# Layernorms that subtract only the mean, with the deviation's factor applied later, in an eight-core decoder kernel

## Chip, cores and metric

The kernel runs on the 8 cores of one Trainium2 chip. Each core computes 2 of the 16 sequences, and no core waits for another. The metric is the device time in microseconds of the slowest core.

## What is computed

Two decoder layers over x (16 sequences of 64 tokens, width 256). Each layer has three blocks and each block reads a layernorm of the running sum x. In the kernel the six blocks are called A to F.

```python
x = x + attn16(layernorm(x))            # A: 16 heads of width 16, with biases
x = x + xattn32(layernorm(x), ctx)      # B: 32 heads of width 8, rotary, keys and values from ctx
x = x + mix_ffn(layernorm(x))           # C: router (softmax, top 4 of 128), 8 units of 128, shared part
x = x + attn16w(layernorm(x))           # D: 16 heads of width 128
x = x + xattn16(layernorm(x), ctx, mask)# E: 16 heads of width 128, 8 key heads from ctx, masked keys
x = x + moe(layernorm(x))               # F: sigmoid gate, 4 of 16 experts, plus a shared expert
# layernorm(x) = (x - mean) / sqrt(var + 1e-5), no gain, no bias
# C and F: silu(h @ Wg) * (h @ Wu) @ Wd; in F each expert's product is weighted by its gate
```

## The kernel before

Each core holds 128 tokens on the 128 partitions. The program is written engine by engine: every engine runs its own list in the order of the text, and semaphores tie the lists together. Nothing is reordered by a compiler. The running sum `y` is PSUM bank 1, columns 0 to 255 (L296). The weights come in through DMAs of the SP queue (L365), in an order of their own.

A layernorm (L1260 to L1272) runs on VectorE, except for one step. VectorE takes the statistics of `y` (L1264, L1265), writes the variance (L1266), subtracts the mean from all 256 columns (L1268) and waits for `rstd_done`. GpSimd computes `rstd`, the power -0.5 of the variance (L1167). VectorE then multiplies two chunks of 128 columns by `rstd` (L1272). TensorE transposes each chunk as it is ready (L440). VectorE copies the first to SBUF and ScalarE the second (`nT`; in F the rounded `f_n_hi`, L1523), and the first products of the block follow.

In A to C ScalarE copies `y` to `x` (`keep_input`, L888) and TensorE brings it back into bank 1 with an identity product (`residual`, L410) ahead of the block's own products. In D, E and F ScalarE writes a rounded `x_hi`, VectorE the rest `x_lo` (L1287), and two identity products bring them back.

What TensorE does around the layernorms is written out by hand. In B it is `keys_e(0)`, `values_e(0)`, the transposes; in C `unit_e(0)`, `values_e(1)`, the transposes; in E `values_by_wo_e(4)`, `values_by_wo_e(5)`, the transposes. In F it is `keep_busy(6)`, six products of zeros that nobody reads, then the transposes. Work of E that depends on ctx only is thus spread over B, C and D.

E has four groups of heads. For each, `scores_e` waits for the bank (`e_wo_out`, a ScalarE copy that frees it), puts the mask in with one product and adds eight score products (L763 to L766). VectorE subtracts the maximum (L1499, L1500), ScalarE takes the exponential (L1090), VectorE normalises (L1506 to L1508), TensorE transposes (L774) and multiplies.

F has nine blocks of hidden units. Each block's weights are split into a rounded part, by ScalarE (`round_hidden`, L934), and a rest (`hidden_rest`, L355). The rests of blocks 0 to 2 are made by GpSimd ahead of F, those of blocks 3 to 8 by VectorE in three parts (704, 352 and 352 columns). TensorE computes block b's gate products and then its up products, and between them block b-3's way down (`down_f`, which ends on `f_g_lo`, the rest made by `gated_lo`, L1572) and block b-2's transposes (L844). VectorE first works out the experts' weights `comb` (L1549 to L1565). Its order after that is, in short:

```python
for b in range(BLOCKS_F):
    if b >= 3: gated_lo(b - 3)
    if b + 2 < BLOCKS_F: hidden_rest(ve, b + 2, 0)       # only if not on GpSimd
    if b >= 2: gated(b - 1)
    if b + 2 < BLOCKS_F: hidden_rest of parts 1 and 2
```

`gated(b)` (L1541) multiplies the silu of the gate by the up product and `comb`. ScalarE's silu of block b (L1140) waits for `gated(b - 2)`.

Of the kernel before, what the change touches and what calls it, by code (L numbers as in the profile page):

```python
# [15 lines left out]
F32R = mybir.dt.float32r  # L16
# [114 lines left out]
BUSY_START, BUSY, FILL_A = 9, 6, 2  # L131
# [11 lines left out]
def decoder(nc, A, out):  # L143
    ctx = ExitStack()
    with ctx:
# [13 lines left out]
        x_hi, x_lo, ident_r = sb("x_hi", [P, D], F32R), sb("x_lo", [P, D], F32R), sb("ident_r", [P, P], F32R)  # L159
# [202 lines left out]
        def _(sp):  # L362
# [28 lines left out]
            sp.wait_ge(x_kept, 9)  # L391
# [5 lines left out]
        def _(pe):  # L397
# [12 lines left out]
            def residual(blk, first=True):  # L410

                if blk < 2:
                    pe.wait_ge(pool_x, blk + 1)
                    mm(y, ident[:], x[:], first, False)
                elif blk == 2:
                    pe.wait_ge(x_kept, 2)
                    mm(y, ident[:], x[:], first, False)
                else:
                    pe.wait_ge(x_kept, 2 * blk - 2)
                    mm(y, ident_r[:], x_hi[:], first, False)  # L420
                    mm(y, ident_r[:], x_lo[:], False, False)

            def output(n, c, hi, lo, last, first=False):

                w_h, w_l = split_hi(n)[:, c, :], split_lo(n)[:, c, :]
                mm(y, hi, w_h, first, False)
# [139 lines left out]
            pe.wait_ge(bk_scaled, 2)  # L566
            values_e(0)
            normed_transposes(1)
# [29 lines left out]
            unit_e(0)  # L598
            values_e(1)
            normed_transposes(2)  # L600
# [74 lines left out]
            def output_d(g, heads=range(GROUP)):  # L675
                pe.wait_ge(w_hi_done, SPLIT_D + g + 1)
                for h in heads:
# [3 lines left out]
                    last = output(SPLIT_D + g, h, d_v_hi[:, g % 2, h], d_v_lo[:, g % 2, h], final, g == 0 and h == 0)  # L681
# [59 lines left out]
            residual(3, False)  # L741
# [8 lines left out]
            values_by_wo_e(4)  # L750
            values_by_wo_e(5)
            normed_transposes(4)

            def scores_e(g):

                if g == 0:
                    pe.wait_ge(mask_done, 1)
                    pe.wait_ge(nT0_done, 5)
                    pe.wait_ge(nT1_done, 5)
                else:  # L760
# [24 lines left out]

            for g in range(GROUPS_E):
                scores_e(g)
            residual(4)
# [76 lines left out]
            for b in range(BLOCKS_F):  # L865
# [3 lines left out]
                if b == 2:  # L869
                    residual(5)  # L870
# [13 lines left out]
        def _(act):  # L884
# [3 lines left out]
            def keep_input(blk):  # L888

                act.wait_ge(normed_done, KC * (blk + 1))  # L890
                copy(x[:] if blk < 3 else x_hi[:], y).then_inc(x_kept, 1)

            def normed_T(blk):
                act.wait_ge(ln_tr, KC * (blk + 1))
                copy(nT[:, 1, :], ps[:, 7, 0:P]).then_inc(nT1_done, 1)
                if blk:
                    keep_input(blk)
# [8 lines left out]
            def keys_e(i):  # L906

                act.wait_ge(e_keys, i + 1)
                copy(e_k[:, i * GROUP:(i + 1) * GROUP, :].rearrange("p h n -> p (h n)"), ps[:, KEYS_E_BANKS[i], :]).then_inc(e_keys_out, 1)
# [82 lines left out]
            narrow_values(HB, 5)  # L992
            keys_e(0)
            values_e(0)
            normed_T(1)
# [26 lines left out]
            copy(logits[:, 0:E_MIX], ps[:, 2, 0:E_MIX]).then_inc(c_router_out, 1)  # L1022
# [3 lines left out]
            act.activation(sh_silu[:], ps[:, 3, 0:256], ACT.Silu).then_inc(c_shsilu, 1)  # L1026
# [3 lines left out]
            act.activation(c_silu[:, 0, :], ps[:, 4, :], ACT.Silu).then_inc(c_silued, 1)  # L1030
            act.wait_ge(c_gate, 2)
            act.activation(c_silu[:, 1, :], ps[:, 5, :], ACT.Silu).then_inc(c_silued, 1)
# [48 lines left out]
            for kv in range(2, 6):  # L1081
# [3 lines left out]
            normed_T(4)  # L1085

            def exp_e(g):
                act.wait_ge(e_sub, g + 1)
                scores = ps[:, SCORES_E[g], 0:GROUP * S]
# [610 lines left out]
```

## Time and profile before

| | |
|---|---|
| median of 3 runs | 153.57 us (153.27 to 153.73) |
| the profiled execution | 154.02 us |
| its slowest core (core 7), first to last instruction | 152.2 us |
| the other cores | 148.6 to 150.9 us (core 0: 150.1 us) |
| TensorE busy on core 7 | 138.5 us, 91% of the span |
| VectorE, ScalarE, GpSimd busy | 94.3, 79.1, 61.4 us |
| DMA | 29.61 MB, over by about 107 us |

The profiled execution is 1.8 us longer than its slowest core's span, which is what lies around the span. All rows below without another word are of core 7. In a line of the timeline the first number is the start and the second the busy time, in us; "x2" is a count; the bracket says how long the engine had been idle before and what ended that.

### The profile page before, as it was taken

Reading aid. Unit: us, or ns where it says so; the run is one execution under the profiler, and the core shown is the slowest. Engines: PE = TensorE matmul, PEld = TensorE weight load, DVE = VectorE, ACT = ScalarE, POOL = GpSimd, SP = SyncE. Lnnn points to the kernel's source line nnn. Section 1 sums busy time; section 2 is a strip of 40 time slices with the busy share of each in tenths; the row PEclk is TensorE's granted clock in tenths of the full one; section 3 lists DMA queues with packets and bytes.
Section 4 is the critical chain, followed back from the end, with each engine's and each line's share of the span. In section 5 each row is a group of like instructions: output and inputs, shape, how many; then the busy total and the mean of one; then the engine's idle time right before and its main releaser. Section 6 shows DMA issues by size and latency. Waiting matters only on the chain.

```text
span 152.2 us, 3036 instructions; the slowest of 8 cores (148.6 to 152.2 us)
## 1 busy us (share of the span) xinstructions
PE 138.5 (91%) x1102; PEld 114.4 (75%) x1102; DVE 94.3 (62%) x262; ACT 79.1 (52%) x159; POOL 61.4 (40%) x88
## 2 busy tenths in 40 slices
PE   6699999789899979999999999989997965999993
PEld 2286878467688869999998887645546965999992
DVE  1547755972578562547377487449735799998251
ACT  3043729785572256663324524144873956886450
POOL 4501154998442013495070610196441050726330
PEclk9999999999999999999999999999999999999999
DMA  6899999999999879989999916992000000000000
GB/s 80 206 291 324 329 314 248 289 318 319 336 312 325 311 204 313 334 290 325 345 338 289 369 41 190 229 370 96 0 0 0 0 0 0 4 2 0 0 4 34
DMA packets 6062, 29.61 MB, mean 195 GB/s; under 512 B 928, under 2 KB 1440, under 8 KB 4640
## 3 DMA queue, kind: packets, MB, share of 16 engines
q1 hardware_dynamic: 6048, 29.42, 62.5%
q8 instruction: 9, 0.15, 0.4%
q14 instruction: 5, 0.04, 0.1%
HBM read 29.29 MB, written 0.13 MB: 193 GB/s over the span
## 4 chain that ended last, share of the span: by engine, by line
PE 70%; DVE 16%; ACT 4%; DMA 3%; issue 3%; POOL 1%; SPq 0%; POOLq 0%; DVEq 0%; ACTq 0%
PE ps L399 64%; DMA w_own<-in_w_a_q 3%; DVE f_parts L355 3%; DVE e L1294 2%; DVE smax L1293 2%; PE ps L844 2%; POOL rstd L1167 1%; DVE stats L1264 1%; PE ps L440 1%; PE ps L493 1%; PE ps L774 1%; ACT L1140 1%; ACT eT L886 1%; DVE normed L1272 1%; DVE nT L1282 1%
## 5 line engine op out<-in xcount | busy, mean ns | idle before, releaser
L1184 POOL TENSOR_TENSOR w_lo<-w_mid,w_hi 128x256 fp32r<-128x256 f32 x31 | 25.2, 814 | 37.3 <-ACT w_hi L886 29.5
L399 PE MATMUL ps<-nT,w_mid 128*128 128x128 f32 x192 | 22.9, 276 | 0.3 <-DVE nT L1282 0.3
L399 PEld LDWEIGHTS ps<-nT,w_mid 128*128 128x128 f32 x192 | 22.0, 192 | 0.9 <-issue 0.8
L399 PE MATMUL ps<-f_parts,f_n_hi 128*128 128x352 f32 x72 | 16.7, 333 | 0.3 <-DVE f_n_hi L1523 0.3
L355 DVE TENSOR_TENSOR f_parts<-w_mid,f_parts 128x352 fp32r<-128x352 f32 (+1 forms) x18 | 12.6, 701 | 0.6 <-ACT f_parts L886 0.3
L886 ACT ACTIVATE f_parts<-w_mid 128x704 fp32r<-128x704 f32 x16 | 12.5, 790 | 0.0
L1167 POOL TENSOR_TENSOR rstd<-var,minus_half 128x1 f32<-128x1 f32 x6 | 3.3, 553 | 22.7 <-DVE var L1266 22.7
L399 PEld LDWEIGHTS ps<-f_parts,f_n_hi 128*128 128x128 f32 x72 | 11.9, 188 | 0.4 <-issue 0.4
L1184 POOL TENSOR_TENSOR w_lo<-w_low,w_hi 128x256 fp32r<-128x256 f32 x12 | 9.0, 746 | 1.1 <-ACT w_hi L886 0.2
L886 ACT ACTIVATE w_hi<-w_mid 128x512 fp32r<-128x512 f32 (+2 forms) x12 | 9.0, 754 | 0.0
L399 PE MATMUL ps<-f_parts,f_n_lo 128*128 128x352 f32 x36 | 8.8, 326 | 0.0
L355 POOL TENSOR_TENSOR f_parts<-w_mid,f_parts 128x352 fp32r<-128x352 f32 (+1 forms) x6 | 7.1, 1179 | 4.2 <-ACT f_parts L886 3.2
L886 ACT ACTIVATE e_vo<-ps 128x512 f32<-128x512 f32 x8 | 4.8, 596 | 7.3 <-PE ps L399 7.3
L399 PE MATMUL ps<-w_low,e_vT 128*64 128x256 f32 x64 | 8.4, 389 | 0.0
L1471 DVE COPY dk<-ps 128x512 f32<-128x512 f32 x4 | 2.8, 692 | 7.5 <-PE ps L399 7.5
L399 PE MATMUL ps<-busy 128*128 128x512 bf16 x17 | 6.1, 513 | 1.3 <-DVE busy L1320 1.3
L1264 DVE BATCH_NORM_STATS2 stats<-ps 128x6 f32<-128x256 f32 x5 | 2.2, 433 | 7.5 <-PE ps L399 7.5
L1572 DVE TENSOR_TENSOR f_g_lo<-ps,f_g_hi 128x256 fp32r<-128x256 f32 (+1 forms) x9 | 3.6, 395 | 5.1 <-ACT f_g_hi L886 4.8
L1140 ACT ACTIVATE f_silu<-ps 128x352 f32<-128x352 f32 x9 | 4.2, 465 | 4.8 <-PE ps L399 2.6
L399 PEld LDWEIGHTS ps<-f_parts,f_n_lo 128*128 128x128 f32 x36 | 6.3, 188 | 0.2 <-DVE f_n_lo L1529 0.2
L399 PE MATMUL ps<-w_hi,f_g_lo 128*128 128x256 f32 x16 | 3.5, 288 | 2.9 <-DVE f_g_lo L1572 2.9
L1541 DVE SCALAR_TENSOR_TENSOR f_g<-f_silu,comb,ps 128x176 f32<-128x176 f32 x16 | 5.6, 394 | 0.2
(268 smaller groups left out, 339.1 us busy)
## 6 DMA issues: line engine op xcount, KB each, us to landing
w_mid<-in_w_d SPq DMA_DIRECT2D x4, 2048.0 KB, 27.9
w_mid<-in_w_f SPq DMA_DIRECT2D x7, 1088.0 KB, 11.1
w_low<-in_w_e SPq DMA_DIRECT2D x4, 512.0 KB, 12.2
w_low<-in_w_c_g SPq DMA_DIRECT2D x2, 512.0 KB, 14.5
w_low<-in_w_c_u SPq DMA_DIRECT2D x2, 512.0 KB, 16.4
w_mid<-in_w_e_g SPq DMA_DIRECT2D x2, 512.0 KB, 18.3
w_low<-in_w_e_g SPq DMA_DIRECT2D x2, 512.0 KB, 6.0
w_own<-in_w_f SPq DMA_DIRECT2D x1, 960.0 KB, 34.4
```

The costliest lines, as they stand in the source:

```text
L355: engine.tensor_tensor(f_lo(b, lo, hi), w(f"f{b}", lo, hi), f_hi(b, lo, hi), ALU.subtract).then_inc(done, 1)
L399: return pe.matmul(o, lhsT, rhs, start=start, stop=stop, skip_group_check=True)
L844: last = pe.transpose(ps[:, 6 + b % 2, i * T:(i + 1) * T], f_g[:, c * P:(c + 1) * P], ident[:])
L886: return act.activation(dst, src, ACT.Copy)
L1140: act.activation(f_silu[:, b % 2, :], ps[:, 2 + b % 2, 0:WIDE_F], ACT.Silu).then_inc(f_silued, 1)
L1167: pool.tensor_tensor(rstd[:], var[:], minus_half[:], ALU.pow).then_inc(rstd_done, 1)
L1184: pool.tensor_tensor(split_lo(n)[:, c], split_src(n)[:, c], split_hi(n)[:, c], ALU.subtract).then_inc(w_lo_done, 1)
L1264: small(ve.bn_stats(stats[:], src))
L1293: small(ve.tensor_reduce(smax[:, n, :].rearrange("p (t v) -> p t v", t=tiles), s3, AX_X, ALU.max))
L1294: ve.tensor_tensor(e[:, n, :].rearrange("p (t v k) -> p t v k", t=tiles, k=S), s3, bcast(smax[:, n, :].rearrange("p (t v) -> p t v", t=til ...
L1541: last = ve.scalar_tensor_tensor(out=f_g[:, at:at + HID_F], in0=f_silu[:, b % 2, units], scalar=comb[:, expert:expert + 1], in1=bank[:, un ...
L1572: ve.tensor_tensor(f_g_lo[:, b % 2, 0:n - T], ps[:, 6 + b % 2, T:n], f_g_hi[:, b % 2, 0:n - T], ALU.subtract).then_inc(f_glo, 1)
```

## The change

A list `CENTERED` names the layernorms of B, C, E and F. They subtract the mean in two chunks of 128 columns, straight from PSUM, and return: no wait for `rstd`, no multiplication. The factor comes in later: as the `scale` of ScalarE's exponential (B, E), of the router's logits, of every silu (C, F) and of the gate's sigmoid, and on VectorE in `sh`, `coef`, the first `f_g` and `comb`. The constants 8 to the power -0.5 and 128 to the power -0.5, which were those scales, go into `mask_b` and into the copy of E's keys. D's layernorm is as before.

`y` stays in bank 1 from C on: `x_hi`, `x_lo`, `ident_r`, their ScalarE and VectorE instructions and the six identity products of D, E and F are gone. The transposes of B, C and E move ahead of one piece of TensorE's other work, and ScalarE's list follows. `keep_busy` in F runs four products rather than six. E's four mask products come before all scores. In F, VectorE runs `gated(1)` at once after `comb`, each `hidden_rest` one block later than before, and ahead of `gated_lo`.

```diff
-BUSY_START, BUSY, FILL_A = 9, 6, 2
+BUSY_START, BUSY, FILL_A = 9, 4, 2
+CENTERED = (1, 2, 4, 5)
...
             pe.wait_ge(bk_scaled, 2)
+            normed_transposes(1)
             values_e(0)
-            normed_transposes(1)
...
             unit_e(0)
+            normed_transposes(2)
             values_e(1)
-            normed_transposes(2)
...
             values_by_wo_e(2)
-            residual(3, False)
             column_sums_d(GROUPS_D - 1)
...
             values_by_wo_e(4)
+            normed_transposes(4)
             values_by_wo_e(5)
-            normed_transposes(4)
...
                 if g == 0:
-                    pe.wait_ge(mask_done, 1)
                     pe.wait_ge(nT0_done, 5)
                     pe.wait_ge(nT1_done, 5)
-                else:
-                    pe.wait_ge(e_wo_out, (0, 3, 4, 6)[g])
                 pe.wait_ge(e_unit_out, 2 * (g + 1))
-                mm(ps[:, SCORES_E[g], 0:GROUP * S], same_seq_r[:], mask_r[:].unsqueeze(1).to_broadcast([P, GROUP, S]), True, False)
...
+            pe.wait_ge(mask_done, 1)
+            for g in range(GROUPS_E):
+                if g:
+                    pe.wait_ge(e_wo_out, (0, 3, 4, 6)[g])
+                mm(ps[:, SCORES_E[g], 0:GROUP * S], same_seq_r[:], mask_r[:].unsqueeze(1).to_broadcast([P, GROUP, S]), True, False)
             for g in range(GROUPS_E):
                 scores_e(g)
-            residual(4)
...
-                if b == 2:
-                    residual(5)
...
-                act.activation(e[:, n, :], e[:, n, :], ACT.Exp, scale=float(h.width) ** -0.5).then_inc(z["exp"], 1)
+                if h is HB and n == 0:
+                    act.wait_ge(rstd_done, 2)
+                act.activation(e[:, n, :], e[:, n, :], ACT.Exp, scale=float(h.width) ** -0.5 if h is HA else rstd[:]).then_inc(z["exp"], 1)
...
             narrow_values(HB, 5)
+            normed_T(1)
             keys_e(0)
             values_e(0)
-            normed_T(1)
+            keep_input(1)
...
-            act.activation(c_silu[:, 0, :], ps[:, 4, :], ACT.Silu).then_inc(c_silued, 1)
+            act.activation(c_silu[:, 0, :], ps[:, 4, :], ACT.Silu, scale=rstd[:]).then_inc(c_silued, 1)
...
-            for kv in range(2, 6):
+            for kv in range(2, 5):
                 values_by_wo_e(kv)
             normed_T(4)
+            values_by_wo_e(5)
...
-            keep_input(5)
             act.wait_ge(f_gate, 1)
-            act.activation(g_score[:], ps[:, 0, 2 * P:2 * P + E_MOE], ACT.Sigmoid).then_inc(f_sig, 1)
+            act.wait_ge(rstd_done, 6)
+            act.activation(g_score[:], ps[:, 0, 2 * P:2 * P + E_MOE], ACT.Sigmoid, scale=rstd[:]).then_inc(f_sig, 1)
...
+                if blk in CENTERED:
+                    for k in range(KC):
+                        cols = slice(k * P, (k + 1) * P)
+                        ve.tensor_scalar(normed[:, cols], src[:, cols], mean_var[:, 0:1], None, ALU.subtract).then_inc(normed_done, 1)
+                    return
...
-            rest_of_input(3)
...
                 if b == 0:
-                    ve.tensor_tensor(f_g[:, 0:SHARED_F], f_silu[:, 0, :], bank, ALU.mult).then_inc(f_gated, 1)
+                    ve.wait_ge(rstd_done, 6)
+                    ve.scalar_tensor_tensor(out=f_g[:, 0:SHARED_F], in0=f_silu[:, 0, :], scalar=rstd[:], in1=bank, op0=ALU.mult,
+                                            op1=ALU.mult).then_inc(f_gated, 1)
...
-            ve.tensor_scalar(comb[:], g_pick[:], g_rec[:], None, ALU.mult).then_inc(f_comb, 1)
+            ve.tensor_scalar(comb[:], g_pick[:], g_rec[:], rstd[:], ALU.mult, ALU.mult).then_inc(f_comb, 1)
...
-            for b in range(BLOCKS_F):
+            gated(1)
+            for b in range(2, BLOCKS_F):
+                if b + 1 < BLOCKS_F and not REST_ON_POOL[b + 1][0]:
+                    hidden_rest(ve, b + 1, 0)
                 if b >= 3:
                     gated_lo(b - 3)
-                if b + 2 < BLOCKS_F and not REST_ON_POOL[b + 2][0]:
-                    hidden_rest(ve, b + 2, 0)
-                if b >= 2:
                     gated(b - 1)
-                if b + 2 < BLOCKS_F:
+                if b + 1 < BLOCKS_F:
                     for part in (1, 2):
-                        if not REST_ON_POOL[b + 2][part]:
-                            hidden_rest(ve, b + 2, part)
+                        if not REST_ON_POOL[b + 1][part]:
+                            hidden_rest(ve, b + 1, part)
```

## Rows read from the trace of the kernel before

**Rows 1.** Windows: span, busy PE, PEld, DVE, ACT, POOL, granted clock, DMA, GB/s

```profile
96.92:99.99 3.07, 2.36 (x18) 1.26 (x19) 1.93 (x7) 1.73 (x5) 1.42 (x2) 1.00 0.95 227
99.99:105.62 5.63, 5.63 (x38) 3.00 (x39) 4.03 (x11) 1.76 (x5) 4.97 (x5) 1.00 0.64 258
115.72:127.31 11.59, 8.70 (x54) 8.29 (x54) 9.46 (x30) 8.27 (x18) 2.35 (x2) 1.00 0.00 0
127.31:149.70 22.39, 22.31 (x151) 21.66 (x151) 15.41 (x35) 13.62 (x33) 9.75 (x11) 1.00 0.01 2
```

**Rows 2.** Timeline, layernorm of F: VectorE, GpSimd and TensorE

```profile
112.82 1.47 PE L399 MATMUL ps<-busy 128*128 128x512 bf16 x6
112.94 0.43 DVE L1264 BATCH_NORM_STATS2 stats<-ps 128x6 f32<-128x256 f32 x1 [2.81 <-PE ps L399]
113.69 0.47 DVE L1268 TENSOR_SCALAR normed<-ps,mean_var 128x256 f32<-128x256 f32 x1
114.57 0.48 DVE L1272 TENSOR_SCALAR normed<-normed,rstd 128x128 f32<-128x128 f32 x2 [0.41 <-POOL rstd L1167]
114.91 0.52 PE L440 MATMUL ps<-ident,normed 128*128 128x128 f32 x2 [0.62 <-DVE normed L1272]
```

**Rows 3.** Groups by form: VectorE and ScalarE instructions that bound the new ones

```profile
L1347 DVE TENSOR_SCALAR qT<-ps,w_own 128x128 f32<-128x128 f32 x2 | 0.7, 347 | 0.5 <-PE ps L399 0.5
L886 ACT ACTIVATE nT<-ps 128x128 f32<-128x128 f32 x7 | 1.9, 275 | 6.6 <-PE ps L440 6.5
L975 ACT ACTIVATE k_var_a<-ps,k_bias,w_own 128x128 f32<-128x128 f32 x2 | 0.8, 454 | 1.2 <-PE ps L399 1.2
```

**Rows 4.** Timeline, TensorE at the layernorms of B and C

```profile
24.70 0.62 PE L399 MATMUL ps<-nT,w_low 128*128 128x128 f32 x3 [0.28 <-DVE nT L1282]
38.54 1.06 PE L399 MATMUL ps<-w_own,w_mid 128*128 128x128 f32 x8
40.63 0.68 PE L399 MATMUL ps<-w_low,nT 128*128 128x128 f32 x4 [0.28 <-DVE nT L1282]
```

**Rows 5.** Timeline, E: the copy that frees a bank, masks, scores, transposes, VectorE

```profile
98.81 0.60 ACT L886 ACTIVATE e_vo<-ps 128x512 f32<-128x512 f32 x1 [0.27 <-PE ps L399]
99.99 0.36 PE L399 MATMUL ps<-mask_r,same_seq_r 128*128 128x256 f32 x1 [0.57 <-ACT nT L886]
100.28 1.08 PE L399 MATMUL ps<-e_g_early,nT 128*64 128x256 f32 x8
105.62 0.38 PE L774 MATMUL ps<-ident,e_p 128*128 128x128 f32 x2
102.74 0.42 DVE L1499 TENSOR_REDUCE e_max<-ps 128x4 f32<-128x256 f32 x1 [0.44 <-PE ps L399]
```

**Rows 6.** Timeline, F from the gate to the end of TensorE's wait

```profile
119.49 0.52 DVE L1536 TENSOR_TENSOR f_g<-f_silu,ps 128x352 f32<-128x352 f32 x1 [0.41 <-ACT f_silu L1140]
121.42 3.78 DVE L355 TENSOR_TENSOR f_parts<-w_mid,f_parts 128x704 fp32r<-128x704 f32 x4
121.47 2.42 POOL L1184 TENSOR_TENSOR w_lo<-w_mid,w_hi 128x256 fp32r<-128x256 f32 x2 [6.22 <-DVE comb L1565]
125.23 0.71 DVE L1541 SCALAR_TENSOR_TENSOR f_g<-f_silu,comb,ps 128x176 f32<-128x176 f32 x2
125.86 1.08 DVE L355 TENSOR_TENSOR f_parts<-w_mid,f_parts 128x352 fp32r<-128x352 f32 x2
126.97 0.29 DVE L1572 TENSOR_TENSOR f_g_lo<-ps,f_g_hi 128x128 fp32r<-128x128 f32 x1
127.18 0.88 DVE L355 TENSOR_TENSOR f_parts<-w_mid,f_parts 128x704 fp32r<-128x704 f32 x1
127.31 0.39 PE L399 MATMUL ps<-w_hi,f_g_lo 128*128 128x256 f32 x1 [2.89 <-DVE f_g_lo L1572]
```

**Rows 7.** Core 0: start of F's layernorm, and windows after the same wait

```profile
109.21 0.43 DVE L1264 BATCH_NORM_STATS2 stats<-ps 128x6 f32<-128x256 f32 x1 [2.81 <-PE ps L399]
124.00:128.40 4.40, 4.40 (x20) 4.22 (x19) 4.02 (x9) 2.84 (x6) 2.36 (x2) 0.61 0.00 0
```

More of the change, by code:

```diff
@@ L390, in _ @@
                 load(f"f{b}")
[L391 removed]
+            sp.wait_ge(x_kept, 3)
             sp.dma_start(out, x[:]).then_inc(stored, 16)
@@ L408, in model_width, with residual, output @@
                 return last
-            def residual(blk, first=True):
+            def residual(blk):
                 if blk < 2:
                     pe.wait_ge(pool_x, blk + 1)
-                    mm(y, ident[:], x[:], first, False)
-                elif blk == 2:
+                else:
                     pe.wait_ge(x_kept, 2)
-                    mm(y, ident[:], x[:], first, False)
-                else:
[L419 to L423, printed above, removed]
+                mm(y, ident[:], x[:], True, False)
+            def output(n, c, hi, lo, last):
                 w_h, w_l = split_hi(n)[:, c, :], split_lo(n)[:, c, :]
-                mm(y, hi, w_h, first, False)
+                mm(y, hi, w_h, False, False)
                 mm(y, lo, w_h, False, False)
@@ L680, in output_d @@
                     final = g == GROUPS_D - 1 and h == GROUP - 1
-                    last = output(SPLIT_D + g, h, d_v_hi[:, g % 2, h], d_v_lo[:, g % 2, h], final, g == 0 and h == 0)
+                    last = output(SPLIT_D + g, h, d_v_hi[:, g % 2, h], d_v_lo[:, g % 2, h], final)
                 if heads[-1] == GROUP - 1:
@@ L890, in keep_input @@
                 act.wait_ge(normed_done, KC * (blk + 1))
-                copy(x[:] if blk < 3 else x_hi[:], y).then_inc(x_kept, 1)
+                copy(x[:], y).then_inc(x_kept, 1)
             def normed_T(blk):
@@ L1021, in _ @@
             act.wait_ge(c_logit, 1)
-            copy(logits[:, 0:E_MIX], ps[:, 2, 0:E_MIX]).then_inc(c_router_out, 1)
+            act.wait_ge(rstd_done, 3)
+            act.activation(logits[:, 0:E_MIX], ps[:, 2, 0:E_MIX], ACT.Copy, scale=rstd[:]).then_inc(c_router_out, 1)
             act.wait_ge(c_sub, 1)
@@ L1025, in _ @@
             act.wait_ge(c_sh, 1)
-            act.activation(sh_silu[:], ps[:, 3, 0:256], ACT.Silu).then_inc(c_shsilu, 1)
+            act.activation(sh_silu[:], ps[:, 3, 0:256], ACT.Silu, scale=rstd[:]).then_inc(c_shsilu, 1)
             act.wait_ge(c_pickT, 1)
@@ L1080, in _ @@
             round_hidden(1, 1)
-            for kv in range(2, 6):
+            for kv in range(2, 5):
                 values_by_wo_e(kv)
             normed_T(4)
+            values_by_wo_e(5)
             def exp_e(g):
                 act.wait_ge(e_sub, g + 1)
+                if g == 0:
+                    act.wait_ge(rstd_done, 5)
                 scores = ps[:, SCORES_E[g], 0:GROUP * S]
-                act.activation(scores, scores, ACT.Exp, scale=float(P) ** -0.5).then_inc(e_exp, 1)
+                act.activation(scores, scores, ACT.Exp, scale=rstd[:]).then_inc(e_exp, 1)
             def probs_e(g):
@@ L1410, in _ @@
             ve.wait_ge(c_shsilu, 1)
-            ve.tensor_tensor(sh[:], sh_silu[:], ps[:, 3, 256:512], ALU.mult).then_inc(c_shm, 1)
+            ve.wait_ge(rstd_done, 3)
+            ve.scalar_tensor_tensor(out=sh[:], in0=sh_silu[:], scalar=rstd[:], in1=ps[:, 3, 256:512], op0=ALU.mult, op1=ALU.mult).then_inc(c_shm, 1)
             def units(n, half, bank, lo, hi):
@@ L1425, in _ @@
             ve.wait_ge(c_coef, 1)
-            small(ve.tensor_scalar(coef[:], ps[:, 2, 0:K_MIX], z_rec[:], None, ALU.mult))
+            small(ve.tensor_scalar(coef[:], ps[:, 2, 0:K_MIX], z_rec[:], rstd[:], ALU.mult, ALU.mult))
             small(ve.tensor_scalar(basis[:], units_of(0), coef[:, 0:1], None, ALU.mult))
@@ L1657, in _const @@
         "mask_a": np.stack([(p // HA.width) % HA.variants == v for v in range(HA.variants)], axis=1).astype(np.float32),
-        "mask_b": np.stack([(p // HB.width) % HB.variants == v for v in range(HB.variants)], axis=1).astype(np.float32),
+        "mask_b": np.stack([(p // HB.width) % HB.variants == v for v in range(HB.variants)], axis=1) * np.float32(HB.width ** -0.5),
         "pos": i["fside_BxSx2_0"][own].reshape(T, 2), "freqs": np.tile(freqs.reshape(1, -1), (T, 1)),
```

17 lines of the change are left out of this document (4 added, 13 removed).

## The prediction, made before the changed kernel ran

> **What bounds the kernel now.** I read the cores first, then the chain that ended last, then windows cut at its turns. The chain is TensorE for most of the span, with VectorE and GpSimd in it at the layernorms. The windows say where TensorE is short of work. In the stretch of E's layernorm it is busy 2.36 of 3.07 us, and after it, in E's heads, all the time. From F's first products to the end of its one long wait it is busy 8.70 of 11.59 us, and from there to the end 22.31 of 22.39 us [rows 1]. So time comes back in two ways only: by ending TensorE's waits sooner, or by taking products from it where it is full.
>
> **The layernorm itself.** In F the subtraction starts at 113.69, the second of the two later steps waits for GpSimd's `rstd`, and the transposes start at 114.91 [rows 2]. After the change the first half is ready one 128-column step after 113.69. A VectorE step of this kind with a pointer operand from PSUM takes 0.35 us [rows 3]; bounds are the 0.47 us of the whole 256 columns [rows 2] and 0.24 us, half of that. With 0.04 us to TensorE the transposes start at 114.08, which is 0.83 us sooner (0.71 to 0.94). Four filler products take 4/6 of 1.47 us, to about 113.8, so they don't stand in the way. F gains 0.83 us, since nothing else was late there: TensorE sat idle for 0.62 us [rows 2].
>
> In B and C TensorE had other work in that time. The transposes now come ahead of four or eight of the short products, and the engine waits for the halves instead. In C: it is free at 38.54 [rows 4], the halves are ready at about 38.96 and 39.34, so it runs the transposes from 39.00 and 39.38, `values_e(1)` for 0.97 us to about 40.46, and the router's products start then, not at 40.63 [rows 4]. Gain 0.2 us, with a little from the rest `nT_lo`, which is then no longer late. In B the same sum gives 24.5 for 24.70 [rows 4], 0.2 us. Bounds 0.1 to 0.3 each: the work that was cover before is now behind, so most of the 0.83 us falls on nothing.
>
> **What the later factor costs.** Waits for `rstd_done` stand in ScalarE's list ahead of B's first exponential, the router's copy, E's first exponential and the sigmoid. GpSimd finishes 0.9 us or less after the subtraction starts, and the first user comes over 2 us later, so they cost nothing; if GpSimd were late, all of ScalarE's list would queue behind. A pointer operand is new on six kinds of instruction. The trace has ScalarE at 275 ns for 128 columns without one and 454 ns with two [rows 3], so about 0.09 us each. On the path lie B's last exponential (0.09 us), the sigmoid and the first silu of F, and then `f_g` as a three-operand form (0.52 us now [rows 6], plus some 0.07 us) and `comb` (0.06 us): 0.31 us before `comb` in F. Bounds 0 and 0.5 us. Elsewhere (C's silus, E's exponentials) TensorE is busy and hides it. The Trainium skill, "ScalarE: Activation LUTs", section "What ACT_TABLE_LOAD costs", puts a pointer operand at about 93 ns; no row of this trace has a silu or exponential with one.
>
> **E.** TensorE loses four mask products and two identity products between 99.99 and 105.62. A mask delays what follows by 0.29 us [rows 5]; eight score products take 0.97 us. But the fourth mask waits for the bank that ScalarE's copy of `values_by_wo_e(5)` frees, and this work is now behind the transposes: transposes at 98.06 and 98.44, the four-group products 98.56 to 99.6, the copy (0.60 us, as at 98.81 [rows 5]) to 100.2, the fourth mask, then scores from 100.51. That is 0.2 us later than the 100.28 of before: the layernorm's gain is gone and a little more. Scores end at 100.51 + 4 x 0.97 = 104.39. The probabilities of group 0 are ready at 104.5, as VectorE's second group starts at 102.57 for 102.74 [rows 5] and it is full from there. So the transposes start at 104.6, 1.0 us before 105.62 [rows 5]; later VectorE and ScalarE keep up to within 0.1 us. Gain in E 0.92 us. Bounds: 0.3 us if VectorE's chain (0.17 us sooner) sets the pace, 1.3 us if the bank's wait is covered. The identity products of D and F (two each) stand just ahead of waits for VectorE and are worth 0.
>
> **F, VectorE's order.** Now: `comb` is done at 121.38, four rests take 3.78 us, `gated(1)` from 125.23, two rests, `gated_lo(0)` from 126.97, and TensorE starts again at 127.31 after 2.89 us idle [rows 6]. `gated_lo(0)` ends 5.89 us after `comb`. After the change stand ahead of it `gated(1)` (0.63 us to the next start), three rests of block 3 and one of block 4; the two small rests of block 4 are behind. Without GpSimd beside them the big rests take 0.88 us and two small ones 1.08 us [rows 6]; the four of before took 3.78 us, 0.94 us more than 2 x 0.88 + 1.08, while GpSimd ran two of its own. Sum: 0.04 + 0.63 + 3.78 + 0.30, about 4.75 us with all of that excess, 4.3 with half. I take 4.6: a gain of 1.29 us (1.12 to 1.6). The first rest of block 3 comes 0.63 us later than before and holds TensorE some 0.3 us, inside a wait that is still 1.7 us long. From there on VectorE needs 0.9 + 0.4 + 0.6 + 1.1 = 3.0 us a block against TensorE's 3.4, so the end of the kernel keeps its 22.39 us [rows 1].
>
> At this place a rule is weighed. The rows have a big rest unharmed and the small ones slowed while GpSimd runs [rows 6]. The Trainium skill, "SBUF — State Buffer", section "Who interferes with whom", says that a VectorE instruction with two SBUF inputs and a GpSimd one that reads SBUF exclude each other, and that one with a single SBUF input does not. By it `gated(1)`, one of whose inputs is in PSUM, would let GpSimd run its first product beside it, the rests would lose only one product's time, and the wait would end 0.3 us sooner than I say.
>
> **Sum.** 0.20 + 0.20 - 0.09 + 0.92 + 0.83 - 0.31 + 1.29 = 3.04 us. The profiled execution was 154.02 us (152.2 us of span, 1.8 us around it), so its counterpart is 151.0 us; the median is 0.45 us below that execution, so I predict 150.5 us. The bounds one by one give 1.7 to 4.5 us; not all lean one way, so this case spans 149.2 to 151.6 us.
>
> **The clock.** Core 7 kept the full granted clock. Core 0 had the same wait, and afterwards a mean of 0.61 over 4.40 us, a fall to 1.2 GHz [rows 7]; from the start of F's layernorm to its end it took 150.1 - 109.21 = 40.9 us, core 7 152.2 - 112.94 = 39.3 [rows 2]. A fall costs 1.6 us. Core 7 is last because its first stage was late, so its gain counts; in another execution the last core may be one with a fall.
>
> **Rivals.**
> 1. VectorE sets E's pace (gain 0.3 us for 0.92), and in F GpSimd's rests and the later block-3 rest take back half of the order's gain. For: VectorE is nearly full in both. Against: the sums above. 153.57 - 3.04 + 0.62 + 0.64 = 151.8 us.
> 2. The slowest core had a fall before and has none now, as its wait in F is 1.1 us shorter: 150.5 - 1.6 = 148.9 us. For: four cores of eight showed it there. Against: the slowest one didn't.
> 3. The fillers removed matter: with four of six products the clock falls at F's layernorm and stays at 1.2 GHz while the first blocks run. 8.70 us of full-clock products stand between 115.72 and 127.31 [rows 1], all before the wait; at half clock they take 8.7 us more, of which the 1.7 us wait hides that much: 150.5 + 7.0 = 157.5 us, slower. It decides from the point where the low stretch adds 3.04 + 0.46 us past the 1.7 us of cover, that is over 5 us of such products. Against: the idle time before the transposes shrinks too, and the falls seen come after longer idle times, and last about 4 us.
> 4. The change doesn't do what it says: halves read from PSUM start no sooner, as TensorE waits for something else (ScalarE's copies, a bank), and new waits for banks in E eat the masks' gain; only pointer costs and some of the order in F remain. 153.2 us or so, no change.
>
> **How the numbers follow.** Forecast 0.63, rival 1 0.18, rival 2 0.09, rival 3 0.04, rival 4 0.06. The range 148.9 to 152.0 takes in the first case's bounds and rivals 1 and 2. About 0.3% (0.46 us) is what a measurement of this kernel can tell from no change. Faster by more: 0.91. Within it: 0.04. Slower: 0.05, rival 3 and a little of rival 4.
>
> **What would show it.** In the profile after: 1.2 us from F's statistics to its first transpose, where it was 2.0; no idle time but the halves' at the layernorms of B and C; E's first scores near 100.5 less the earlier gains, and a stretch of E that is 0.9 us shorter; TensorE's wait for `f_g_lo` near 1.7 us for 2.89; the last stretch still 22.4 us. It would be wrong if the transposes of E waited on the fourth mask for longer, if the granted clock fell in F on the slowest core, or if blocks 3 to 8 of F waited for rests.

## The result and the profile after

The changed kernel takes 149.72 us (median), the kernel before beside it 153.65 us; the ratio is 0.973 (95% interval 0.9686 to 0.9775). I had predicted 150.5 us, between 148.9 and 152.0. One of the changed kernel's four executions was slow (160.0 us, with two cores at a mean granted clock of 0.86), and the ratio leaves it out. The profiled execution took 149.87 us. This is the head of its page, and three lines of the list of cores:

```profile
span 146.9 us, 3010 instructions; the slowest of 8 cores (144.6 to 147.6 us)
```

```profile
core 0: 147.6 us, clock 0.977
core 4: 145.2 us, clock 1.000
core 7: 146.3 us, clock 0.988
```

The span is that of whichever core was last, and how late its first loads were is part of it. So I measure each stage on every core, from VectorE's first instruction of one layernorm to that of the next. On core 4 after the change (timeline of VectorE):

```profile
18.25 0.43 DVE L1264 BATCH_NORM_STATS2 stats<-ps 128x6 f32<-128x256 f32 x1 [0.86 <-PE ps L401]
34.20 0.43 DVE L1264 BATCH_NORM_STATS2 stats<-ps 128x6 f32<-128x256 f32 x1 [0.99 <-PE ps L401]
48.30 0.43 DVE L1264 BATCH_NORM_STATS2 stats<-ps 128x6 f32<-128x256 f32 x1 [0.79 <-PE ps L401]
92.68 0.43 DVE L1264 BATCH_NORM_STATS2 stats<-ps 128x6 f32<-128x256 f32 x1 [1.87 <-PE ps L401]
107.89 0.43 DVE L1264 BATCH_NORM_STATS2 stats<-ps 128x6 f32<-128x256 f32 x1 [2.74 <-PE ps L401]
```

The differences are the stages B to E; F goes to the end of the span, and so holds the transfer of the result out of the core. That transfer takes 2.1 us from its issue to the end of the span on every core of these two kernels, but up to 3.7 us on some cores of the runs below, with nothing else changed (shown at e8). Cores on which the clock doesn't fall in a stage, no late transfer holds B, and the last transfer takes 2.1 us agree within about 0.05 us, so a stage tells a tenth of a microsecond. The table is of such cores, in us:

| kernel | B | C | D | E | F |
|---|---|---|---|---|---|
| before | 15.95 | 14.67 | 44.38 | 16.02 | 39.29 |
| after | 15.95 | 14.10 | 44.38 | 15.21 | 37.31 |
| e1 old order | 15.95 | 14.10 | 44.37 | 15.21 | 38.81 |
| e2 no fill | 15.95 | 14.10 | 44.39 | 15.21 | 37.3 |
| e3 mask late | 15.95 | 14.10 | 44.37 | 15.15 | 37.3 |
| e4 GpSimd waits | 15.65 | 14.08 | 44.37 | 15.21 | 37.3 |
| e5 no factor in F | 15.95 | 14.10 | 44.39 | 15.21 | 37.02 |
| e6 factor first | 16.73 | 14.86 | 44.38 | 15.98 | 38.08 |
| e7 before, new order | 15.95 | 14.69 | 44.38 | 16.02 | 37.78 |
| e8 zero products | 15.95 | 14.09 | 44.38 | 15.21 | 37.32 |
| e9 e3 and e4 | 15.66 | 14.09 | (46.6) | 15.15 | 37.3 |
| e10 old places | 16.04 | 14.32 | (46.6) | 14.31 | 37.3 |
| e11 e9, rounding later | 15.66 | 14.10 | (46.6) | 15.15 | 37.3 |
| e12 three edits | 15.65 | 14.08 | 44.38 | 14.30 | 37.3 |

So the change is worth 0.00 in B, 0.57 in C, 0.81 in E and 1.98 in F, 3.36 us in all. The rows of core 4 after the change follow, stage by stage.

**F's layernorm** (answers to [rows 2]; TensorE and VectorE):

```profile
108.64 0.60 DVE L1271 TENSOR_SCALAR normed<-ps,mean_var 128x128 f32<-128x128 f32 x2
...
107.78 1.04 PE L401 MATMUL ps<-busy 128*128 128x512 bf16 x4
109.04 0.59 PE L437 MATMUL ps<-ident,normed 128*128 128x128 f32 x2 [0.23 <-DVE normed L1271]
109.84 0.58 PE L401 MATMUL ps<-f_parts,f_n_hi 128*128 128x352 f32 x2 [0.21 <-DVE f_n_hi L1520]
```

The transposes start 109.04 - 107.89 = 1.15 us after the statistics, where it was 1.97, and TensorE waits 0.23 us for 0.62. F's first products start 1.95 us after them, 0.83 us sooner than before.

**B and C** (TensorE; answers to [rows 4]; then VectorE and GpSimd in B):

```profile
20.72 2.01 PE L401 MATMUL ps<-nT,w_low 128*128 128x128 f32 x16
...
35.35 0.59 PE L437 MATMUL ps<-ident,normed 128*128 128x128 f32 x2 [0.30 <-DVE normed L1271]
...
36.67 0.61 PE L401 MATMUL ps<-w_low,nT 128*128 128x128 f32 x4
37.03 0.72 PE L401 MATMUL ps<-w_hi,nT_hi 128*128 128x512 f32 x2
```

```profile
22.14 0.67 DVE L1382 TENSOR_TENSOR qT<-rot,rot_sw 128x128 f32<-128x128 f32 x1
...
23.25 0.51 DVE L1382 TENSOR_TENSOR qT<-rot,rot_sw 128x128 f32<-128x128 f32 x1
...
21.94 0.73 POOL L1176 TENSOR_TENSOR x_sb<-x_sb,bias_rows 128x256 f32<-128x256 f32 x1 [2.14 <-ACT x_sb L880]
```

B's projections and C's router both start 2.47 us after their statistics, where it was 2.79 and 2.78. In B this start is 0.32 us sooner and the stage no shorter: the two `qT` additions now lie beside GpSimd's addition and its first `w_lo` and take 0.67 and 0.51 us.

In C the first wide products, those with `nT_hi`, start 2.83 us after the statistics. Before they started 3.38 us after them, right behind ScalarE's rounding. On core 7 before, whose statistics of C start at 37.85 (ScalarE, TensorE):

```profile
40.76 0.42 ACT L886 ACTIVATE nT_hi<-nT 128x256 fp32r<-128x256 f32 x1
...
41.23 0.73 PE L399 MATMUL ps<-w_hi,nT_hi 128*128 128x512 f32 x2
```

**E** (TensorE; answers to [rows 5]; then VectorE's first probabilities, before on core 7 and after on core 4):

```profile
93.83 0.59 PE L437 MATMUL ps<-ident,normed 128*128 128x128 f32 x2 [0.17 <-DVE normed L1271]
94.34 1.08 PE L401 MATMUL ps<-w_low,e_vT 128*64 128x256 f32 x8
95.36 1.15 PE L401 MATMUL ps<-mask_r,same_seq_r 128*128 128x256 f32 x4
96.44 1.95 PE L401 MATMUL ps<-e_g_early,nT 128*64 128x256 f32 x16
...
100.44 0.44 PE L766 MATMUL ps<-ident,e_p 128*128 128x128 f32 x2 [0.32 <-DVE e_p L1505]
```

```profile
104.20 0.48 DVE L1508 SCALAR_TENSOR_TENSOR e_p<-ps,any_key,e_sum 128x256 f32<-128x256 f32 x1
```

```profile
99.90 0.48 DVE L1505 SCALAR_TENSOR_TENSOR e_p<-ps,any_key,e_sum 128x256 f32<-128x256 f32 x1
```

The scores start 3.76 us after the statistics, where it was 3.36: later, as the fourth mask waits for ScalarE's copy. The transposes of the probabilities come 7.76 us after them, where it was 8.70, and TensorE now waits for VectorE there. The first probabilities themselves are hardly sooner: ready 7.70 us after the statistics, where it was 7.76. Before, TensorE was still busy for 0.94 us with scores, masks and identity products when they were ready.

**F, from the gate to TensorE's wait** (VectorE, GpSimd, TensorE; answers to [rows 6]):

```profile
113.87 0.58 DVE L1534 SCALAR_TENSOR_TENSOR f_g<-f_silu,rstd,ps 128x352 f32<-128x352 f32 x1 [0.43 <-ACT f_silu L1140]
...
115.59 0.29 DVE L1563 TENSOR_SCALAR comb<-g_pick,g_rec,rstd 128x16 f32<-128x16 f32 x1
115.92 0.71 DVE L1540 SCALAR_TENSOR_TENSOR f_g<-f_silu,comb,ps 128x176 f32<-128x176 f32 x2
116.54 3.37 DVE L357 TENSOR_TENSOR f_parts<-w_mid,f_parts 128x704 fp32r<-128x704 f32 x4
119.94 0.29 DVE L1570 TENSOR_TENSOR f_g_lo<-ps,f_g_hi 128x128 fp32r<-128x128 f32 x1
...
115.97 2.07 POOL L1184 TENSOR_TENSOR w_lo<-w_mid,w_hi 128x256 fp32r<-128x256 f32 x2 [6.47 <-DVE comb L1563]
...
120.29 0.39 PE L401 MATMUL ps<-w_hi,f_g_lo 128*128 128x256 f32 x1 [1.52 <-DVE f_g_lo L1570]
```

`comb` ends 7.99 us after the statistics, where it was 8.44. From there TensorE starts again 4.41 us later, where it was 5.93: 1.52 us from the order. Its wait is 1.52 us for 2.89 [rows 6], and from there to the end of the span it takes 24.91 us, where core 7 before took 152.2 - 127.31 = 24.89.

**Core 0, the last one.** TensorE and ScalarE in B's softmax, and then windows (columns as in [rows 1]):

```profile
27.42 0.66 PE L490 MATMUL ps<-ident,e 128*128 128x128 f32 x4 [1.16 <-ACT e L934]
...
25.70 1.06 ACT L880 ACTIVATE g_hi<-w_low 128x1024 fp32r<-128x1024 f32 x1 [0.32 <-DMA w_low<-in_w_c_g]
```

```profile
26.00:30.00 4.00, 2.84 (x44) 2.20 (x43) 2.52 (x5) 4.00 (x7) 3.61 (x6) 0.94 0.99 298
30.00:37.00 7.00, 6.75 (x50) 5.42 (x51) 1.75 (x6) 2.35 (x5) 4.04 (x6) 0.55 0.98 333
```

ScalarE's rounding `g_hi` waits for a transfer on this core, whose first stage ended early (17.77 us), the second exponential is late, TensorE waits 1.16 us where core 4 waits 0.72, and the granted clock falls from 2.4 to 1.2 GHz: B takes 18.86 us, 2.9 more than elsewhere. The last core before had a first stage of 21.91 us. Core 0 against that core: 4.14 sooner in A, 2.91 later in B, 0.58, 0.80 and 2.00 less in C, E and F, together the 4.6 us from 152.2 to 147.6.

### The profile page after: what moved, and what is told of

Read it like the earlier page. It is cut to its first block, busy times and chain, and to the rows that moved or that the text cites. A ratio compares the mean times of both kernels' runs of the same rounds, so it can differ in the third digit from the quotient of the medians.

```text
span 146.9 us, 3010 instructions; the slowest of 8 cores (144.6 to 147.6 us)
## 1 busy us (share of the span) xinstructions
PE 134.7 (92%) x1094; PEld 111.2 (76%) x1094; DVE 92.3 (63%) x254; ACT 79.9 (54%) x156; POOL 60.0 (41%) x88
## 4 chain that ended last, share of the span: by engine, by line
PE 67%; DVE 20%; ACT 5%; issue 4%; DMA 2%; POOL 1%; DVEq 0%; POOLq 0%; ACTq 0%
PE ps L401 61%; DVE f_parts L357 2%; DMA x_sb<-in_x 2%; PE ps L437 2%; PE ps L840 2%; DVE stats L1264 2%; DVE smax L1293 1%; PE ps L490 1%; PE ps L766 1%; DVE e L1294 1%; ACT e L934 1%; ACT L1140 1%; DVE qT L1382 1%; POOL rstd L1167 1%; DVE mean_var L1265 1%
## 5 line engine op out<-in xcount | busy, mean ns | idle before, releaser
L1184 POOL TENSOR_TENSOR w_lo<-w_mid,w_hi 128x256 fp32r<-128x256 f32 x31 | 24.1, 779 | 36.9 <-ACT w_hi L880 28.9
L357 DVE TENSOR_TENSOR f_parts<-w_mid,f_parts 128x352 fp32r<-128x352 f32 (+1 forms) x18 | 13.2, 734 | 0.4
L1140 ACT ACTIVATE f_silu<-ps,rstd 128x352 f32<-128x352 f32 x9 | 5.0, 558 | 2.6 <-PE ps L401 2.6
L880 ACT ACTIVATE d_v_sb<-ps 128x512 f32<-128x512 f32 x4 | 2.4, 598 | 6.0 <-PE ps L401 6.0
```

Source lines behind the costliest of these rows:

```text
L357: engine.tensor_tensor(f_lo(b, lo, hi), w(f"f{b}", lo, hi), f_hi(b, lo, hi), ALU.subtract).then_inc(done, 1)
L880: return act.activation(dst, src, ACT.Copy)
L1140: act.activation(f_silu[:, b % 2, :], ps[:, 2 + b % 2, 0:WIDE_F], ACT.Silu, scale=rstd[:]).then_inc(f_silued, 1)
L1184: pool.tensor_tensor(split_lo(n)[:, c], split_src(n)[:, c], split_hi(n)[:, c], ALU.subtract).then_inc(w_lo_done, 1)
```

## The experiments

A time of a whole kernel holds what the clock and the last transfer did on its last core, so the verdicts go by stages.

**e1, the old order.** VectorE's list in F as before, the rest as changed.

```diff
-            gated(1)
-            for b in range(2, BLOCKS_F):
+            for b in range(BLOCKS_F):
...
```

> The changed kernel with VectorE's old order in F: rests two blocks ahead, gated(1) behind four rests. Stage lengths of the changed kernel on an undisturbed core, from one layernorm's statistics to the next: B 15.95, C 14.10, D 44.38, E 15.21, and F 37.31 us to the end. My theory: the order alone is worth what stands between comb and TensorE's restart, 4.41 us now for 5.93 us before, so F becomes 38.8 us (+1.5) and TensorE's wait for f_g_lo 3.0 us; the kernel is 1.5 us slower than the changed one, some 151.2 us. Rival: TensorE would have caught up elsewhere, and F grows by under 0.7 us.

Core 7, the one without a fall (VectorE, TensorE):

```profile
115.77 3.77 DVE L357 TENSOR_TENSOR f_parts<-w_mid,f_parts 128x704 fp32r<-128x704 f32 x4
...
121.65 0.39 PE L401 MATMUL ps<-w_hi,f_g_lo 128*128 128x256 f32 x1 [3.03 <-DVE f_g_lo L1570]
```

F 38.81, so the order is worth 1.50 us, as the theory had it, and the four rests are back at 3.77. On the other seven cores the clock fell after the wait, and F took 40.1 to 40.5 us. Ratio to the kernel before 0.992 (0.9875 to 0.997).

**e7, the order alone.** The kernel before with that order.

> The kernel before, with VectorE's new order in F alone. Theory (the order's gain of 1.5 us stands by itself): TensorE's wait for f_g_lo 1.4 us for 2.89, F 37.7 us for 39.25 on a core without a clock fall, B to E as before (15.95, 14.67, 44.38, 16.02), ratio 0.990. Rival (it needs the sooner comb or the fewer rests around it): F 38.3 or more.

```profile
122.46 0.39 PE L399 MATMUL ps<-w_hi,f_g_lo 128*128 128x256 f32 x1 [1.41 <-DVE f_g_lo L1572]
```

F 37.78 us on cores 0 to 3, a gain of 1.51 us: the theory held. On the others it is 38.0 to 38.1 us, as their last transfer takes 2.3 to 2.4 us. The ratio is 0.980 (0.9774 to 0.9825), more than 1.51 of 153.65 us. No core had a fall in F here, where four of eight had one before; core 2 had one in B (19.92 us), behind a wait of 1.52 us.

**e2, no fillers in F.** `BUSY` 0 for 4.

> The changed kernel with no filler product at F's layernorm (0 for 4, and 6 before the change). My theory: the four fillers end before the transposes are due, so no stage grows at the full clock: E 15.2, F 37.3 us. Rival (the clock one of the prediction): without them the granted clock falls to 1.2 GHz in F's first blocks on most cores, a fall of about 3.4 us there costs up to 1.7 us, less what the 1.5 us wait for f_g_lo covers.

Windows of core 4 (columns as in [rows 1]):

```profile
110.00:111.00 1.00, 1.00 (x6) 0.96 (x5) 0.00 (x0) 0.00 (x0) 0.00 (x0) 0.62 0.00 0
111.00:112.00 1.00, 1.00 (x6) 1.00 (x5) 0.00 (x0) 0.17 (x1) 0.00 (x0) 0.50 0.00 0
```

On five of eight cores the clock fell at the start of F, and F took 37.6 to 38.0 us there: 0.3 to 0.7 us. So the rival's fall is there, and it is cheaper than the 1.7 us it named; on the other three cores F is 37.3 us, as the theory had it. With four fillers no core of the changed kernel fell there; in e6, with four fillers and transposes 0.8 us later, one core did. The wait for `f_g_lo` takes up 0.5 to 0.8 us of such a fall: it is 0.7 to 1.0 us on the five cores, for 1.52. Ratio 0.975 (0.967 to 0.983).

**e5, no factor in F.** The sigmoid, the silus, the first `f_g` and `comb` lose their pointer operand.

```diff
-ACT.Silu, scale=rstd[:]).then_inc(f_silued, 1)
+ACT.Silu).then_inc(f_silued, 1)
...
```

> The changed kernel, with the deviation's factor left out of F: sigmoid, silus, the first f_g and comb are without a pointer operand (so F is computed with centred values that are never scaled). Theory (the pointer operands ahead of comb cost about 0.3 to 0.4 us on the path): from F's statistics to the end of comb 7.6 us for 7.99, and F 37.0 us on a core without a clock fall for 37.31. Rival (waits hide them): comb no sooner, F 37.3.

Core 3, whose statistics start at 107.96:

```profile
115.42 0.23 DVE L1562 TENSOR_SCALAR comb<-g_pick,g_rec 128x16 f32<-128x16 f32 x1
```

`comb` ends 7.69 us after the statistics, 0.30 sooner, and F takes 37.02 us: the operands cost 0.29 us, and all of it is on the path.

**e6, the factor first again.** B, C, E and F subtract all 256 columns, wait for `rstd` and multiply. Places, order, masks and `y` stay as changed.

```diff
-                if blk in CENTERED:
-                    for k in range(KC):
-                        ...
-                    return
```

> The changed kernel, with the layernorms of B, C, E and F as they were before: subtract all 256 columns, wait for rstd, multiply (the later factors stay, so the factor goes in twice). Orders, y in PSUM, masks and VectorE's order stay changed. Theory (the halves' early start is worth 0.8 us in F, and little where TensorE has other work): F 38.1 us for 37.31, C 14.5 or so for 14.10, E 15.6 for 15.21, B 16.2 for 15.95. Rival (the gain of C and E is from y staying in PSUM, the masks and the places of the transposes alone): C 14.1 and E 15.2, only F longer.

The transposes on core 0, in C and in E:

```profile
36.74 0.52 PE L437 MATMUL ps<-ident,normed 128*128 128x128 f32 x2 [1.12 <-DVE normed L1272]
...
95.98 0.52 PE L437 MATMUL ps<-ident,normed 128*128 128x128 f32 x2 [1.00 <-DVE normed L1272]
```

The halves are worth 0.76 to 0.78 us in each of the four stages, given the new places. The theory had the full size for F only. In B the new place with a full layernorm is 0.78 us worse than the kernel before, in C 0.19 worse, and in E as good (15.98 for 16.02). So the changed kernel's gain in E stands and falls with the halves.

**e10, the old places.** The opposite: the halves stay, and the transposes of B, C and E and ScalarE's copies go back.

```diff
             values_by_wo_e(4)
-            normed_transposes(4)
             values_by_wo_e(5)
+            normed_transposes(4)
```

> The changed kernel, with the transposes of B, C and E (and ScalarE's copies) back behind the last piece of TensorE's other work, as they stood before; the halves stay. Theory (the early halves need the new places: behind the other work the transposes come 0.5 us later, and the copies of nT are waited for again): B 16.0 us for 15.95, C 14.35 for 14.10, E 15.5 for 15.21, F 37.31. Rival (the halves alone bring it all, and the places nothing, as the router's and B's products start as early either way): B 15.95, C 14.1, E 15.2.

This kernel, e9 and e11 ran on another chip, where the granted clock fell to 0.81 in D in all three (on some of cores 4 to 7 in C too), so I read B, C, E and F alone, C from cores 0 to 3. Their medians were 154.4 to 155.3 us, and that of the kernel before 158.0 us there. TensorE on core 3, whose statistics start at 95.75:

```profile
95.64 1.95 PE L401 MATMUL ps<-w_low,e_vT 128*64 128x256 f32 x16
97.52 0.44 PE L437 MATMUL ps<-ident,normed 128*128 128x128 f32 x2
97.72 0.96 PE L401 MATMUL ps<-mask_r,same_seq_r 128*128 128x256 f32 x4
98.61 1.95 PE L401 MATMUL ps<-e_g_early,nT 128*64 128x256 f32 x16
```

B and C came as the theory had them: the new places are worth 0.09 and 0.22 us. In E both were wrong. With the old place E takes 14.31 us, 0.90 less than as changed. Both pieces of `values_by_wo_e` run while VectorE subtracts, the copies that free the banks are done by 98.24, and the masks fill the time in which `nT` is copied. The scores start 2.86 us after the statistics, for 3.76. No run has the halves without the masks' move, or the masks' move without the halves, in the old place, so the 1.71 us to the kernel before (16.02 to 14.31) stay undivided between them.

**e3, the fourth mask late.** It goes between the scores of the first and the second group.

> The changed kernel with the fourth mask product put behind the first group's scores, the other three left where they are. My theory: in the changed kernel all scores wait for the fourth mask, and that for ScalarE's copy of values_by_wo_e(5); the first scores start 3.76 us after E's statistics (3.36 before the change). Now they start at about 3.0 us, VectorE's chain starts 0.7 us sooner and E falls from 15.21 to 14.5 to 14.8 us. Rival: TensorE is full enough in E that the copy's wait only moves behind the first scores: E stays at 15.1 to 15.2.

E 15.15 us, 0.06 less: the rival was right. The first group's scores start 3.23 us after the statistics, 0.53 sooner, but the second group's stand behind the mask, and VectorE takes them 5.69 us after the statistics for 5.76. From the second group on VectorE has no idle time, so its start sets E's end. In e10 it takes them at 4.86. Ratio 0.979 (0.975 to 0.983).

**e8, two products of zeros** added into `y` where the identity products stood, in D, E and F.

> The changed kernel, with two products of zeros of the size of the identity products that went, added into y where those stood in D, E and F. Theory (they stood just ahead of waits and were worth 0 in D and F, and 0.2 us at most in E, where VectorE's chain now sets the pace after the scores): D 44.38, E 15.21, F 37.31 unchanged. Rival (TensorE is full there): 0.2 us more in each, F 37.5, E 15.4, D 44.6.

D, E and F are unchanged within 0.02 us: beside the other changes, the six products cost nothing. On five cores F took 38.6 to 38.9 us, and neither the products nor the clock had a part in that. On core 1 (38.60 us) VectorE's last copy starts 34.76 us after the statistics (142.42 - 107.66), as on core 4 of the changed kernel (142.65 - 107.89), and the granted clock is 1.00 up to there. What is longer is the transfer of the result. Core 1, then core 4 of this run (VectorE's copy; DMA issues, the last number is us to landing):

```profile
142.42 0.42 DVE L1595 COPY x_sb<-ps 128x256 f32<-128x256 f32 x1 [1.28 <-PE ps L401]
...
out<-x_sb SPq DMA_DIRECT2D x1, 128.0 KB, 3.0
```

```profile
out<-x_sb SPq DMA_DIRECT2D x1, 128.0 KB, 1.7
```

In e3 two cores had the same (38.2 and 38.3 us), in e9 to e11 more. What makes this transfer slower on some cores is open. Ratio 0.9905 (0.981 to 1.000).

**e4, GpSimd waits in B** until both `qT` are done before it adds.

```diff
+            pool.wait_ge(hs["b"]["qT"], KC)
             add_bias(1)
```

> The changed kernel with GpSimd's addition of the bias for B's residual held back until VectorE has made both halves of B's queries. B has not become shorter by the change (15.95 for 15.94 us), though its first projection starts 0.3 us sooner. My theory: VectorE's two query additions (0.67 and 0.51 us for 0.29 before) collide with GpSimd's bias addition and first weight rest, as all read two operands from SBUF. Held back, they take 0.29 us and B falls to 15.5 to 15.6 us. Rival: the gain went to the exponentials' scale operand (0.72 us for 0.63) and ScalarE's order, and B stays at 15.9; or GpSimd, now late, delays C's rests or its rstd, and C grows by what B gains.

Core 4, VectorE:

```profile
22.04 0.29 DVE L1383 TENSOR_TENSOR qT<-rot,rot_sw 128x128 f32<-128x128 f32 x1
...
22.98 0.29 DVE L1383 TENSOR_TENSOR qT<-rot,rot_sw 128x128 f32<-128x128 f32 x1
```

B 15.65 us on four cores, 0.30 less, and nothing lost in C there. In the changed kernel `rot` and `rot_sw`, which have one input in PSUM, keep their 0.28 to 0.29 us beside GpSimd. Cores 1 and 3, where ScalarE's `g_hi` waited for a transfer, took 16.0 and 16.1 us, and cores 5 and 7, where the clock fell, 18.1 and 19.3.

**e9, e3 and e4 together.** The mask stands as in e3, between the scores of the first and the second group.

> The changed kernel with two edits of before together: E's fourth mask after the second group's scores, and GpSimd's addition in B held until both qT are done. Theory (they are independent): B 15.65 us for 15.95 and E 15.15 for 15.21, so 0.36 us less in all on a core without a clock fall; C 14.10, D 44.38, F 37.31 as in the changed kernel. Rival (GpSimd's later start in B is paid for in C): C 14.4 and no gain.

B 15.66, C 14.09, E 15.15: independent. On core 2 TensorE waited for the second exponential for 1.50 us, and B took 19.22.

**e11, e9 with the rounding later.**

```diff
             narrow_exp(HB, 0)
-            round_weights(SPLIT_BUFS)
             narrow_exp(HB, 1)
...
             keys_e(1)
+            round_weights(SPLIT_BUFS)
             narrow_attnT(HB)
```

> As the kernel with both edits, and in B ScalarE rounds the fourth piece of C's weights (1.06 us) after the second copy of E's keys and no longer between the first two exponentials. Theory (that rounding holds the second exponential, so TensorE waits 0.72 us, and over 1 us on early cores, where the rounding itself waits for a DMA, and there the granted clock falls and costs 3 us): TensorE's wait before B's second set of transposes under 0.2 us, B 15.2 us for 15.65, no core with a clock fall in B, and the slowest core about 0.4 us below that of the kernel with both edits, more in executions in which one fell. Rival (TensorE's own work bounds B's exponentials, or the later rounding is missed in C): B 15.6, C 14.4 or more.

TensorE in B on core 2 of e9, then on core 4 of e11:

```profile
27.59 0.66 PE L490 MATMUL ps<-ident,e 128*128 128x128 f32 x4 [1.50 <-ACT e L939]
```

```profile
26.67 0.66 PE L490 MATMUL ps<-ident,e 128*128 128x128 f32 x4 [0.48 <-ACT e L939]
```

The stage stays at 15.66: the rival is right on that, VectorE's subtractions hold the exponentials instead (ScalarE waits 0.60 us for one). But all eight cores have 15.65 to 15.66, and none has the long wait. How much that matters can be counted over the twelve other profiled executions: on 14 of their 96 cores this wait is over 1 us, and on 7 of the 14 the clock fell and B took 2.8 to 4 us more; of the 82 cores with a shorter wait 2 fell. In e11 and e12 none of 16 did. At the rate of 9 falls on 96 cores, none on 16 would come by chance about one time in five (an estimate from these counts), so the edit is shown to end the long waits, and not yet the falls.

**e12, three edits** on the changed kernel: E's old place, e4's wait, e11's rounding.

> The changed kernel with three edits: E's transposes back behind the last piece of values by Wo (the four masks stay together), GpSimd's addition in B held until both qT are done, and ScalarE's rounding of the fourth piece of C's weights behind the second copy of E's keys. Theory (E's new place costs 0.90 us, since the masks ahead of the scores then wait for a copy that the old place has covered; in B the addition costs 0.30 us): B 15.65, C 14.10, D 44.38, E 14.30, F 37.3 us on a core without a clock fall, 1.2 us less than the changed kernel, so a ratio to the kernel before of about 0.965; and no early core with a TensorE wait over 1 us ahead of B's second set of transposes. Rival (E's 14.30 came of the lower clock in D on that chip, which let copies and loads get ahead): E 15.2 here where D is 44.38, ratio 0.971.

148.56 us for 153.60 us, ratio 0.9656 (0.9628 to 0.9683), and no core of the profiled execution had a fall in B or in F. E 14.30 with D at 44.38: the gain isn't the other chip's. The sum of the stages is 1.2 us below the changed kernel's. This version beats both.

## Why the prediction was right, point by point

The total came out within 0.8 us, and by stages 3.36 us for 3.04. Its terms were less good than its sum: B came 0.11 and E 0.11 us short, C 0.37 and F 0.17 over, and that they partly cancelled is luck. So is part of the total, as the median also holds how early the last core started and where its clock fell.

- **Layernorm of F**, +0.83: the products start 0.83 us sooner, and 0.77 of it reaches the end (e6). The two half-subtractions take 0.60 us together, where I had 0.73, which did not matter to the first transpose.
- **Pointer operands in F**, -0.31: 0.29 by e5. A silu of F takes 0.56 us for 0.47, an exponential of E 0.44 for 0.37. The Trainium skill, "ScalarE: Activation LUTs", section "What ACT_TABLE_LOAD costs", has about 93 ns for each pointer operand. The trace agrees: 0.07 to 0.09 us.
- **Order in F**, +1.29: 1.52 in the trace, 1.50 by e1, 1.51 by e7. The step that missed is the price of the four rests: I took 4.6 us from `comb` to the end of `gated_lo(0)`, and it came to 120.23 - 115.88 = 4.35. The first `f_g` product now lies beside GpSimd, GpSimd's two take 2.07 us for 2.42, and VectorE's four rests 3.37 for 3.78: one by one, two of the small rests took 0.94 us before, and one does now. The Trainium skill, "SBUF — State Buffer", section "Who interferes with whom", has a VectorE instruction with one SBUF input leave GpSimd alone and one with two exclude a GpSimd instruction that reads SBUF. The trace agrees, and 0.23 of the 0.3 us weighed in the prediction showed; no run here takes GpSimd's work away to test it alone.
- **F's last stretch** keeps its length: 24.91 us for 24.89.
- **Layernorm of B**, +0.20, with the exponential's -0.09: the products start 0.32 us sooner and the stage gains 0.00. The step that failed is that the start would carry through. VectorE's two additions `qT`, both of whose inputs are in SBUF, moved next to GpSimd's and took 0.60 us more between them. e4 holds GpSimd back and finds the 0.30. By the section of the Trainium skill named above these additions, with two SBUF inputs, and GpSimd's exclude each other, and `rot` and `rot_sw` don't. The trace agrees, with 0.67 and 0.51 us for the first and 0.28 for the others.
- **Layernorm of C**, +0.20: 0.57. The router starts 0.31 us sooner, at the upper bound. "A little from the rest `nT_lo`" was the mis-sized term, and named the wrong wait: 0.24 us lie between the router's products and the first wide ones, which started 0.05 us behind ScalarE's `nT_hi` before (41.18 and 41.23) and don't wait now; that leaves 0.02 us for `nT_lo`. e6 and e10 split the stage: 0.76 from the halves given the place, 0.22 from the place given the halves.
- **E**, +0.92: 0.81. The mechanism held in the main: TensorE was late for the first probabilities and, with the masks out from between the scores, no longer is. The transposes come 0.94 us sooner, where I had 1.0. The identity products had no share: put back, they cost nothing (e8), since TensorE waits 0.32 us there. The scores start 0.40 us later, not 0.2, and VectorE now sets the pace from the second group on, as in rival 1; its 0.3 us left out how late TensorE had been. What I didn't price is the place of the moved transposes by itself: with both halves and the old place the stage gains 1.71 us (e10), and the new place gives 0.90 back, since the banks' copies then lie behind it.
- **Rival 2**, a core spared a fall. With a wait of 2.9 to 3.0 us for `f_g_lo` (before, e1) the clock fell behind the wait on 11 of 16 cores; in the eight profiled executions with 1.4 to 1.5 us (after, e3 to e8, e12) on 3 of 64: core 7 after, core 6 of e3, core 7 of e6. So shorter waits go with fewer falls, and e7's gain is larger than its 1.51 us. How much of the 3.9 us between the medians that is stays open.
- **Rival 3**, a fall at F's start, does not happen in the changed kernel's profiled execution. Without any filler it costs at most 0.7 us, not 7 (e2), as the clock is full again ahead of the wait, on its core 1 from 7.3 us after F's statistics on.
- **What I didn't foresee**: a fall in B, on a core ahead of its transfers, made one of the earliest cores the last. It is not the change's alone, as core 2 of e7, with B as before, had one too.

## What to carry to other kernels

Price a change of an operation's cost and a change of its place in a list as two terms: here the same step was worth 0.8 us with one and lost 0.9 us with the other. When a producer becomes faster, the work to pull forward is what its consumer needs next, and independent work whose results free a bank is best left in front, where it hides the producer. And after each gain look at what the engines now do at the same time, since a sooner start (0.32 us in B) can be eaten whole by a neighbour.

## What the runs showed of the hardware that I had not expected

- VectorE's addition of two 128x128 tiles from SBUF took 0.29 us alone, and 0.67 and 0.51 us with GpSimd instructions on SBUF tiles beside it.
- A fall of the granted clock to 1.2 GHz costs by where it lies: 2.4 to 4.0 us in B (the longer wait ahead of it included), 1.3 to 1.7 us behind the wait in F, and 0.3 to 0.7 us ahead of that wait, which takes up part of it. A long wait of TensorE makes it likely and no more: e4's core 3 waited 1.28 us in B without a fall, and its core 5 waited 0.72 and had one.
- The same transfer of 128 KB out of the core landed 1.7 us after its issue on most cores and up to 3.3 us after it on others, and lengthened the span by as much. Where the last stage is longer, the granted clock of its windows tells this from a fall.
